# Constant mask rows in four copies, and new order tables, in a fused transformer kernel

### What is the reference?

```python
D, H, L, F = 128, 16, 4, 512          # HD = 8
for i in range(L):
    xn = layer_norm(x, ln1_w[i], ln1_b[i])
    x = x + mha(xn, mask, ...)         # mask = causal (-inf above) + ALiBi slopes
    xn = layer_norm(x, ln2_w[i], ln2_b[i])
    h = gelu(xn @ ffn1_w[i].T + ffn1_b[i])
    x = x + (h @ ffn2_w[i].T + ffn2_b[i])
# mha: softmax(q @ k.T / sqrt(HD) + mask) @ v, then the output projection
```

### Which lines change?

The source rows of two kinds of transfer get four copies in SBUF, one per pair of heads in half a stack: q_rows grows from [13, 512] to [13, 4, 512], and a new tile later_rows, [11, 4, 512], is filled once at the start. Source and destination of such a transfer are then both one contiguous stretch of 4 KB per row, where the source was 1 KB read four times through a broadcast. The five order tables are replaced. PE's starts at another item (a rotation of the loop) and swaps some neighbours, mT0 moves ahead of f1_0; on ACT hik comes before hiq and qe, ke, midk, oraw0 and others shift by one to a few items; on DVE nm0 moves from behind R36 to behind R31; GpSimd's and SyncE's tables are rearranged.

```diff
--- before.py
+++ after.py
@@ -87,31 +87,31 @@
 
 
 PE_ORDER = order("""
-    M0:2 E21:0 f2_1:-2 M1:2 E22:0 proj:-1 E23:0 M2:2 PV12:0 E0:1 M3:2 PV13:0 E1:1 M4:2 f2_2:-2 E2:1 M5:2 PV14:0
-    E3:1 PV15:0 M6:2 E4:1 M7:2 PV0:1 E5:1 M8:2 oT0:0 E6:1 mT1:1 PV1:1 E7:1 M9:2 PV2:1 PV3:1 E8:1 M10:2 ln1T:4
-    E9:1 PV4:1 M11:2 E10:1 v:2 E11:1 PV5:1 M12:2 E12:1 q:4 oT1:0 E13:1 M13:2 PV6:1 M14:2 E14:1 f2_3:-2 PV7:1
-    M15:2 E15:1 k:4 M16:2 E16:1 PV8:1 M17:2 E17:1 ln2T:-1 E18:1 M18:2 PV9:1 M19:2 E19:1 f1_0:-1 f1_1:-1 mT0:2
-    f1_2:-1 f1_3:-1 M20:2 PV10:1 PV11:1 M21:2 E20:1 f2_0:-1 onT:0
+    E2:1 M5:2 PV14:0 E3:1 PV15:0 M6:2 M7:2 E4:1 PV0:1 M8:2 E5:1 oT0:0 mT1:1 E6:1 PV1:1 M9:2 E7:1 PV2:1 PV3:1
+    E8:1 M10:2 ln1T:4 E9:1 M11:2 PV4:1 E10:1 v:2 E11:1 PV5:1 M12:2 E12:1 q:4 oT1:0 M13:2 E13:1 PV6:1 PV7:1 E14:1
+    M14:2 f2_3:-2 M15:2 E15:1 k:4 M16:2 E16:1 PV8:1 M17:2 E17:1 ln2T:-1 E18:1 M18:2 PV9:1 M19:2 E19:1 mT0:2
+    f1_0:-1 f1_1:-1 f1_2:-1 f1_3:-1 M20:2 PV10:1 PV11:1 E20:1 M21:2 f2_0:-1 onT:0 M0:3 E21:1 f2_1:-1 E22:1 M1:3
+    proj:0 E23:1 M2:3 PV12:1 M3:3 E0:2 PV13:1 M4:3 E1:2 f2_2:-1
 """)
 ACT_ORDER = order("""
-    X19:1 X20:1 X21:1 xnT:4 X22:1 X23:1 X24:1 X25:1 qe:4 X26:1 X27:1 X28:1 xh:-1 X29:1 X30:1 X31:1 ke:4 X32:1
-    X33:1 X34:1 X35:1 xnTb:-1 X36:1 X37:1 X38:1 g0:-1 g1:-1 g2:-1 g3:-1 X39:1 X40:1 X41:1 onTe:0 X42:1 X43:1
-    oraw0:1 X44:1 X45:1 hiq:4 X46:1 X47:1 hik:4 X0:2 X1:2 midq:4 X2:2 X3:2 X4:2 X5:2 X6:2 oraw1:1 X7:2 X8:2 X9:2
-    X10:2 X11:2 X12:2 X13:2 X14:2 X15:2 X16:2 midk:4 X17:2 X18:2
+    xnT:4 X22:1 X23:1 X24:1 qe:4 X25:1 X26:1 X27:1 X28:1 X29:1 xh:-1 X30:1 ke:4 X31:1 X32:1 X33:1 X34:1 X35:1
+    xnTb:-1 X36:1 X37:1 X38:1 g0:-1 g1:-1 g2:-1 g3:-1 X39:1 X40:1 onTe:0 X41:1 X42:1 hik:4 X43:1 X44:1 oraw0:1
+    X45:1 X46:1 hiq:4 X47:1 X0:2 X1:2 midq:4 X2:2 X3:2 X4:2 X5:2 X6:2 oraw1:1 X7:2 X8:2 X9:2 X10:2 X11:2 X12:2
+    X13:2 X14:2 X15:2 X16:2 X17:2 midk:4 X18:2 X19:2 X20:2 X21:2
 """)
 DVE_ORDER = order("""
-    R31:1 R32:1 R33:1 R34:1 R35:1 R36:1 nm0:1 R37:1 R38:1 R39:1 mc0:1 sta:4 R40:1 R41:1 R42:1 R43:1 xo0:-2 nm1:1
-    R0:2 R1:2 xo1:-2 R2:2 R3:2 x:-1 R4:2 R5:2 R6:2 R7:2 R8:2 R9:2 xo2:-2 R10:2 R11:2 R12:2 R13:2 R14:2 R15:2
-    R16:2 R17:2 mc1:1 on0:0 R18:2 R19:2 R20:2 R21:2 stb:-1 R22:2 R23:2 Vp:2 R24:2 R25:2 on1:0 R26:2 R27:2 R28:2
-    R29:2 xo3:-2 R30:2
+    R33:1 R34:1 R35:1 R36:1 R37:1 R38:1 R39:1 mc0:1 sta:4 R40:1 R41:1 R42:1 R43:1 xo0:-2 nm1:1 R0:2 R1:2 R2:2
+    xo1:-2 R3:2 x:-1 R4:2 R5:2 R6:2 R7:2 R8:2 R9:2 xo2:-2 R10:2 R11:2 R12:2 R13:2 R14:2 R15:2 R16:2 R17:2 mc1:1
+    on0:0 R18:2 R19:2 R20:2 R21:2 stb:-1 R22:2 R23:2 Vp:2 R24:2 R25:2 on1:0 R26:2 R27:2 R28:2 R29:2 xo3:-2 R30:2
+    R31:2 nm0:2 R32:2
 """)
 POOL_ORDER = order("""
-    restq:2 mask14:-1 mask15:-1 xh1_0:3 mask0:0 xh1_1:3 xh1_2:3 mask1:0 restk:2 mask2:0 mask3:0 xh1_3:3 mask4:0
-    lowq:2 mask5:0 pw:-2 mask6:0 lowk:2 mask7:0 mask8:0 xb_next:-2 mask9:0 mask10:0 xb:-1 mask11:0 mask12:0 rs:4
-    mask13:0
+    mask13:-1 mask14:-1 restq:2 restk:2 mask15:-1 mask0:0 xh1_3:3 lowq:2 mask1:0 mask2:0 mask3:0 mask4:0 mask5:0
+    pw:-2 lowk:2 mask6:0 mask7:0 mask8:0 xb_next:-2 mask9:0 mask10:0 mask11:0 rs:4 xb:-1 xh1_0:4 xh1_1:4
+    mask12:0 xh1_2:4
 """)
 SP_ORDER = order("""
-    wof:-1 xln:4 refill0:2 wqk:4 maxin0:1 wv:2 refill1:2 maxin1:1 pout:3 xout:-2 xres:0
+    wof:-1 wqk:4 xln:4 refill0:2 maxin0:1 xres:0 refill1:2 maxin1:1 wv:3 pout:3 xout:-2
 """)
 
 
@@ -159,7 +159,8 @@
         KS = two("k_stack", [P, PAIRS, T], BF16)
         causal = sb("causal", [CAUSAL_ROWS, 3, P], BF16)
         causal_T = sb("causal_T", [CAUSAL_ROWS, 3, TB, P], BF16)
-        q_rows = sb("q_rows", [2 + CAUSAL_ROWS, T], BF16)
+        q_rows = sb("q_rows", [2 + CAUSAL_ROWS, PAIRS // 2, T], BF16)
+        later_rows = sb("later_rows", [CAUSAL_ROWS, PAIRS // 2, T], BF16)
         Vp = two("v_padded", [P, TB, H, VOCT])
         xnT = two("xnT", [P, T])
         PT = [sb(f"probsT{j}", [P, 2, 4, T - j * P]) for j in range(TB)]
@@ -264,7 +265,8 @@
         def _(sp):
             sp.wait_ge(consts_init, 1)
             sp.wait_ge(causal_init, 1)
-            sp.dma_start(q_rows[2:2 + CAUSAL_ROWS, :], causal_T[:, 0, :, :].rearrange("r b t -> r (b t)")).then_inc(const_in, 16)
+            sp.dma_start(q_rows[2:2 + CAUSAL_ROWS, :, :], causal_rows(0, PAIRS // 2)).then_inc(const_in, 16)
+            sp.dma_start(later_rows[:, :, :], causal_rows(1, PAIRS // 2)).then_inc(const_in, 16)
             for e in range(2):
                 top = HALF * e
                 for p in range(2):
@@ -300,7 +302,7 @@
                     need(sp, score_ready, NSCORE * n + NSCORE // 2 * (i + 1))
                     for e in range(2):
                         sp.dma_start(QS[p][HALF * e + EXP_ROWS:HALF * (e + 1), 4 * i:4 * i + 4, :],
-                                     causal_rows(1, PAIRS // 2)).then_inc(max_in[i][p], 16)
+                                     later_rows[:, :, :]).then_inc(max_in[i][p], 16)
                     need(sp, read["mT", i], n + 1)
                     for c in range(2):
                         for e in range(2):
@@ -319,8 +321,7 @@
                     need(sp, scoresT_ready, NEXP * (n - 2) + NEXP // 2 * (i + 1))
                     ms = slice(4 * i, 4 * i + 4)
                     for e in range(2):
-                        sp.dma_start(QS[p][HALF * e + ALIBI_END:HALF * (e + 1), ms, :],
-                                     q_rows[:, :].unsqueeze(1).to_broadcast([2 + CAUSAL_ROWS, PAIRS // 2, T])).then_inc(stack_in[i][p], 16)
+                        sp.dma_start(QS[p][HALF * e + ALIBI_END:HALF * (e + 1), ms, :], q_rows[:, :, :]).then_inc(stack_in[i][p], 16)
                         for qk, stack in ((0, QS[p]), (1, KS[p])):
                             for row, part, count in ((0, 0, 3), (24, 1 if qk else 0, 2), (40, 2 if qk else 0, 1)):
                                 src = scr[p][qk, part:part + count].rearrange("c (d m e) t -> e (c d) m t", m=PAIRS, e=2)[e, :, ms, :]
@@ -336,7 +337,7 @@
 
         @block.tensor
         def _(pe):
-            pe.wait_ge(const_in, 16 * 19)
+            pe.wait_ge(const_in, 16 * 20)
             pe.wait_ge(vp_init, 2)
 
             def scores_for_exp(t, n):
@@ -527,7 +528,7 @@
             for p in range(2):
                 nc.vector.memset(nm_p[p][:, :, :, :, :].rearrange("p c e m i -> p (c e m i)"), 0.0)
                 nc.vector.memset(Vp[p][:, :, :, :].rearrange("p b h c -> p (b h c)"), 0.0)
-            nc.vector.memset(q_rows[:, :], 0.0)
+            nc.vector.memset(q_rows[:, :, :], 0.0)
             dve.drain()
             for p in range(2):
                 for r in range(QUADS):
```

### What did one profiled run look like?

One profiled execution on the slowest core, in us unless ns is written; L12 is line 12 of the kernel. 1 busy time (PEld: TensorE's weight loads), 2 busy tenths in 40 slices (PEclk: granted clock), 3 DMA queues, 4 the chain that ended last, 5 costly groups with the idle time before them and its releaser, 6 DMA issues. The chain is left out here.

```text
span 3230.4 us, 91932 instructions
## 1 busy us (share of the span) xinstructions
PE 2970.0 (92%) x30724; PEld 1641.9 (51%) x30724; DVE 2612.4 (81%) x7224; ACT 2393.7 (74%) x4721; POOL 1692.1 (52%) x3124
## 2 busy tenths in 40 slices
PE   0279999999999999999999999999999985999999
PEld 0134555555555555555555555555555544777776
DVE  6288888888888888888888888888888833777776
ACT  0168888898898889888889898998888872333333
POOL 4346666666666666666666666666666531101010
PEclk9999999999999999999999999999999997999999
DMA  4334444444444444444444444444444412101010
GB/s 136 76 83 116 125 120 117 117 121 120 117 115 118 125 133 123 119 117 121 121 116 115 121 126 128 122 121 117 120 122 116 106 51 63 40 26 39 26 39 11
DMA packets 311249, 328.25 MB, mean 102 GB/s; under 512 B 52127, under 2 KB 273298, under 8 KB 310818
## 3 DMA queue, kind: packets, MB, share of 16 engines
q1 hardware_dynamic: 310818, 322.76, 36.8%
HBM read 219.41 MB, written 75.55 MB: 91 GB/s over the span
## 5 line engine op out<-in xcount | busy, mean ns | idle before, releaser
L466 ACT ACTIVATE probsT<-scoresT 128x512 f32<-128x512 f32 (+2 forms) x3072 | 1448.0, 527 | 263.6 <-PE scoresT L358 211.4
L556 DVE TENSOR_REDUCE nmax_before<-work 128x1 f32<-128x384 f32 (+2 forms) x1792 | 1007.3, 608 | 75.4 <-PE work L391 62.9
L374 PE MATMUL pv<-probsT,v_padded 128*32 128x512 f32 (+3 forms) x8192 | 740.9, 444 | 3.5 <-POOL probsT L646 3.3
L556 DVE TENSOR_REDUCE nmax<-work 128x4 f32<-128x512 f32 x1024 | 657.9, 684 | 63.9 <-PE work L391 56.5
L646 POOL TENSOR_SCALAR_AFFINE_SELECT probsT<-probsT 128x512 f32<-128x512 f32 x1024 | 641.1, 626 | 0.0
L391 PE MATMUL work<-k_stack,q_stack 64*128 64x128 bf16 (+3 forms) x7168 | 530.2, 244 | 61.1 <-DMA k_stack<-parts_dram 36.5
L391 PEld LDWEIGHTS work<-k_stack,q_stack 64*128 64x128 bf16 (+1 forms) x7168 | 255.3, 95 | 455.5 <-issue 178.7
L644 POOL TENSOR_TENSOR words<-words 1x1 f32<-1x1 f32 x1024 | 187.2, 183 | 535.7 <-ACT probsT L466 534.3
L354 PE MATMUL scoresT<-q_stack,k_stack 64*128 64x128 bf16 x4096 | 396.1, 222 | 9.6 <-ACT probsT L466 9.1
L358 PE MATMUL scoresT<-q_stack,k_stack 53*128 53x384 bf16 (+2 forms) x3072 | 400.3, 272 | 0.0
L354 PEld LDWEIGHTS scoresT<-q_stack,k_stack 64*128 64x128 bf16 x4096 | 184.4, 94 | 330.4 <-ACT probsT L466 223.6
(11 more groups left out here) (134 smaller groups left out, 3811.8 us busy)
## 6 DMA issues: line engine op xcount, KB each, us to landing
parts_dram<-parts SPq DMA_DIRECT2D x128, 384.0 KB, 3.3
w_of<-wof_dram SPq DMA_DIRECT2D x64, 707.0 KB, 4.8
q_stack<-parts_dram SPq DMA_DIRECT2D x256, 96.0 KB
k_stack<-parts_dram SPq DMA_DIRECT2D x256, 96.0 KB
x_ln<-residual_stream SPq DMA_DIRECT2D x64, 256.0 KB, 5.9
q_stack<-parts_dram SPq DMA_DIRECT2D x256, 64.0 KB
k_stack<-parts_dram SPq DMA_DIRECT2D x256, 64.0 KB
x_res<-residual_stream SPq DMA_DIRECT2D x64, 256.0 KB, 2.8
```

Of the source, the lines that this page charges most:

```text
L374: last = nc.tensor.matmul(PV[32 * a:32 * a + 32, j * P:T], Vp[p][:, j, 4 * r + a, :], PT[j][:, r % 2, a, :], start=(s in (0, 12)), stop=(s ...
L466: nc.scalar.activation(to, scores, ACT.Exp).then_inc(exp_done, 1)
L556: nc.vector.tensor_reduce(to, work_bank("M", t, n, e)[:, 0:count * width].rearrange("p (m c) -> p m c", m=count), AX.X, ALU.max, negate=Tr ...
```

### How long did it take before?

| | |
|---|---|
| median of 3 runs | 3239.64 us |
| profiled execution | 3232.16 us, span 3230.4 us |
| PE busy in the span | 2970.0 us (92%) |
| DVE busy | 2612.4 us (81%) |
| ACT busy | 2393.7 us (74%) |
| GpSimd busy | 1692.1 us (52%) |
| DMA packets | 311249, 328.25 MB, of which 273298 under 2 KB |

### What was expected?

It took the transformer stage as bound by PE (busy 2164 of 2200 us) and ACT (1973), tied by three score banks, with PE's refill waits removable. Sum: 3240 - 22 (rows) - 13 (tables), about 3205 us, range 3155 to 3255.

### Did it help?

The edit saved 0.92% of the run time.

With the change the kernel takes 3209.61 us (median of 5 runs, 3205.41 to 3214.49), before it 3239.64 us (3229.28 to 3243.94 in the same comparison). The ratio is 0.9908, 95% interval 0.989 to 0.9926: 30 us less.

The account below looks back on a forecast made before the run.

Parts of the forecast that it names:

- the rows: SyncE's mask-row transfers in the refill: one piece per row, 922 and 844 ns to 353 to 500; 22 us less in the sum.
- The wait: PE's waits for the stacks' refill in the transformer stage: 24.2 us in 36 waits should mostly vanish, say 20, up to 25.
- The tables: New orders in the transformer stage, mostly neighbour swaps on PE, a rotation and earlier first-octet maxima: 10 to 15 us less.
- The way to the slower side: GpSimd's new order holds masks and PE's weighted values 0.5 us more in each of 64 steps: about 3262 us; slower, chance 0.16.

### Why the prediction came true, and which of its steps did not

**The main cause** of the 30 us is the new order of SyncE's transfers: the load of x_res (a step's residual input), 256 KB, no longer stands ahead of the refill of the score stacks q_stack and k_stack, for which PE waits with a step's first tiles of scores. With the tables of ACT, GpSimd and SyncE alone the kernel took 3199.3 us, and with that one load put back ahead of the refill 3232.7 us, beside 3234 to 3235 for the kernel before. PE's stops for the refill show it too: over 59 steps they were 27.2 us before, 7.6 in the kernel after, 4.0 with the three tables, and 16.2 with x_res put back. The gain needs GpSimd's order with it: with x_res alone moved the stops were 4.8 us, but the kernel took 3252.5 us, since GpSimd's add xb (128x512, of x_res and a bias that lands with the weights w_of) then started sooner and ran on top of DVE's small operations on the row maxima; with SyncE's new table and GpSimd's rs (the layer norm's scale) moved ahead of xb, which takes xb away from them, it took 3213.0.

**How much a moved load is worth.** The queues are full there. Windows of 2 us of the kernel before, the last two columns the busy share of the DMA engines and GB/s:

```profile
1437.05:1439.05 2.00, 2.00 (x27) 0.88 (x26) 1.73 (x4) 1.71 (x5) 1.21 (x3) 1.00 0.85 254
1439.05:1441.05 2.00, 2.00 (x21) 0.85 (x22) 1.76 (x7) 1.92 (x5) 0.04 (x1) 1.00 0.94 357
```

At 357 GB/s, 256 KB take about 0.73 us (an estimate), and in the kernel that had SyncE's new table and xb behind rs, which took 3213.0 us, the first half's refill had landed 0.79 us sooner (median 22.25 instead of 23.04 us of the step). How close the two are may be partly chance, since the load of the weights w_qk, 130 KB, changed its place too, from right behind the refill to ahead of it. The Trainium skill, page "DMA: Bandwidth & Descriptors", section "Specifications", gives about 358 GB/s as the limit of HBM for one core; the 357 GB/s of this window, in which some transfers read no HBM, stand close to it.

**The step that failed: the rows.** The prediction put about 22 of 35 us on the constant mask rows laid out in four copies, since a transfer of one piece per row should cost SyncE 353 to 500 ns instead of 922 and 844. It cost 866 and 770 ns after. The packets did fall, from 311249 to 292905, so the number of pieces is not what most of SyncE's time goes into. The new rows alone, under the old tables, gave a ratio of 0.9994 (0.9982 to 1.0006): 2 us, not told from none.

**The wait was named rightly.** The prediction took PE's waits for the refill as what can go: 24.2 us on PE, and 57.9 us, which it called the weight loads' and which are both together (24.2 + 33.7). They fell to 5.3 and 17.0 us. What removed them was not a shorter issue but what SyncE issues around the refill.

**The tables were undersized and looked at in the wrong place.** The prediction gave them 10 to 15 us; without the new rows they gave a ratio of 0.9921, 25.6 us. It looked at DVE's early maxima, PE's neighbours and GpSimd's places, and named no move of SyncE's. PE's and DVE's tables alone made the kernel no faster (1.0017), and beside the other three they cost 11 us (3210.1 against 3199.3 us). Why was not isolated by a run. The trace of the kernel after has two candidates: DVE waits for x_ln for 54.5 us in it, against 10.8 with the three tables, and DVE's cast of the second half's maxima is stretched beside GpSimd's work:

```profile
1127.80 1.59 POOL L658 TENSOR_SCALAR xh<-x_ln,mv,rs 128x128 f32<-128x128 f32 x2
1129.22 0.18 DVE L563 TENSOR_TENSOR nmax<-nmax,nmax_before 128x24 f32<-128x24 f32 x1
1129.48 0.70 DVE L566 CAST nm_parts<-nmax 128x32 bf16<-128x32 f32 x1
```

**The way to the slower side** was that GpSimd's new order would hold the masks and with them the weighted values. That did not come: PE's idle time ahead of them fell from 3.5 to 0.2 us. GpSimd's real danger was another: its add xb on top of DVE's small operations, which made the kernel with x_res alone moved 0.5% slower.

So the 3205 us, 4.6 below the measured 3209.6, rest on two terms that missed in opposite directions: the rows gave about 2 instead of 22 us, the tables 26 instead of 13. That their sum came out is luck.

What stays open: the shorter stops for the refill are 20 of the 30 us of the whole change; the other 10 were not placed. Of the 36 us of the three tables, 21 are had with SyncE's order and the move of rs and xb. The other 14 come from the rest of ACT's and GpSimd's tables. The traces place 11 of them: an undisturbed step is 37.87 instead of 38.04 us long, because PE's second tile of scores hardly waits for DVE any more (2.8 instead of 12.4 us), whose combination of the row maxima no longer meets a mask of GpSimd's (0.18 instead of 0.52 us). No run moved that mask alone. Nor did one move w_qk alone.

### What carries over to other kernels?

Where an engine waits for a DMA and the DMA engines are over 80% busy ahead of it, count the bytes issued just before that transfer, and right behind it, and move what is not urgent away; shaving 0.06 us off its own issue gained nothing here. Look afterwards at what now starts sooner: a load that lands earlier lets another engine start earlier, and it may land on top of a small operation of a third. Tables of several engines are to be tried as a set and as subsets, since here one subset was 1.3% slower than before and another 0.3% faster than all five together.

### What did the runs show of the hardware?

- An add of 128x512 f32 on GpSimd and DVE's cast of 128x32 from f32 to bf16 did not run side by side: the cast took 1.28 us instead of 0.18 and ended with the add. Beside GpSimd's masking of 128x512 (0.62 us), DVE's combination of 128x24 f32 took 0.52 us instead of 0.18 and ended within 0.05 us of it. DVE's reductions of scores, which read `work`, took the same beside GpSimd's operations as alone (0.55 and 0.68 us, medians of two shapes). The Trainium skill, page "GPSIMD Engine Reference", section "Specifications", says that GpSimd shares its SBUF interfaces with VectorE and that DVE instructions with two SBUF inputs or in a 2-port mode contend with it. For the combination, which has two SBUF inputs, the trace agrees; the cast has one, and whether it ran in such a mode no run shows. The trace also has the size: up to 1.1 us for an operation of 32 elements a partition.
- A transfer that reads 13 rows of 4 KB from SBUF in one piece each occupied SyncE for 856 to 866 ns, one that reads each row's 1 KB four times 922 to 936 ns; the transfers of 32 to 96 pieces of 1 KB from DRAM took 293 to 530 ns (medians of the six kinds).
